# Running sums stored turned, every fourth piece of h in plain fp32, and a new interleaving in a fused eight-layer kernel

## What was changed

- Running sums: a second small product makes them turned (16 rows of 128 steps), VectorE copies them out, and they are stored in contiguous rows; after the spread ScalarE reads each head's 128 values side by side instead of every fourth.
- Experts of the wide layers: one piece in four (c = 0) is now held once, in fp32 (h_whole), and multiplied with the fp32 weights by one plain product; for it nothing is rounded, copied or subtracted. The other three are as before, hh always by ScalarE. The weights of c = 0 are no longer split. H_SLOTS goes from 6 to 5 and two slots for whole pieces are added.
- Some pairs of waits change places.
- FILL: the counts add up, by place, from 36 to 21 (Z), 19 to 22 (XT), 61 to 56 (TRANS), 8 to 6 (experts XT), 19 to 10 (choice), 3 to 1 (state XT), 4 to 3 (conv), 6 to 20 (mix) and 8 to 13 (gated). ORDER is new for all four engines.

```diff
-H_SLOTS = 6
+H_SLOTS, WHOLE_SLOTS = 5, 2
+WHOLE = (0,)
+SPLIT = (1, 2, 3)
...
+            if whole(l, g):
+                wait(eng, y_chunk, nth(WHOLE, m - WHOLE_SLOTS) + 1 if m >= WHOLE_SLOTS else env.moe_chunks(1))
+                nc.scalar.activation(h_whole[m % WHOLE_SLOTS][:, :], ps(env.h_bank[use]), ACT.Gelu,
+                                     bias=w.b1[l][:, g:g + 1]).then_inc(drained, 1)
+            else:
...
+                if split_h(l):
+                    nc.scalar.activation(hh[:, s % HR, :], ps(env.h_bank[use]), ACT.Gelu, bias=w.b1[l][:, g:g + 1])
+                nc.scalar.activation(h[:, slot(l, b, g), :], ps(env.h_bank[use]), ACT.Gelu,
+                                     bias=w.b1[l][:, g:g + 1]).then_inc(drained, 1)
...
-            if not high_on_act(g):
-                nc.vector.tensor_copy(hh[:, n % HR, :], h[:, n % HB, :]).then_inc(high_done, 1)
...
+            if whole(l, g):
+                eng.wait_ge(drained, env.h_use["chunk", l, b, g] + 1)
+                nc.tensor.matmul(y, w.w2_raw[l][:, e, c, :], h_whole[whole_before(l, b, g) % WHOLE_SLOTS][:, :],
+                                 start=c == 0, stop=c == HC - 1).then_inc(y_chunk, 1)
...
     def spread_sums(sp, b):
 
-        sp.wait_ge(cum_dve, b + 1)
-        sp.dma_start(sums_dram[b].rearrange("r (l h) -> l r h", h=HEADS), acum[:, b, :].rearrange("l (r h) -> l r h", h=HEADS))\
-            .then_inc(sums_stored, 16)
+        sp.wait_ge(sums_turned, b + 1)
+        sp.dma_start(sums_dram[b], acum_T[:, b, :]).then_inc(sums_stored, 16)
...
-            rows = sums_row[:, b, r, :].rearrange("p (l h) -> p h l", h=HEADS)
+            rows = sums_row[:, b, r, :].rearrange("p (h l) -> p h l", h=HEADS)
...
+            nc.vector.tensor_copy(acum_T[:, b, :], ps_small[0:RH, P:2 * P]).then_inc(sums_turned, 1)
...
+            nc.tensor.matmul(ps_small[0:RH, P:2 * P], dA[:, b, :], tri[:, :], start=True, stop=True)
             nc.tensor.matmul(ps_small[:, RH:2 * RH], tri[:, :], dA[:, b, :], start=True, stop=True)
...
-    "Z": [[12, 1], [12, 3], [1, 1], [1, 5]],
+    "Z": [[4, 0], [6, 0], [6, 4], [0, 1]],
...
-    "choice": [[7, 4], [8, 0], [0, 0]],
+    "choice": [[7, 0], [1, 0], [2, 0]],
...
-    "mix": [2, 0, 3, 0, 0, 1, 0, 0],
-    "gated": [0, 0, 0, 1, 1, 2, 4, 0],
+    "mix": [0, 1, 1, 6, 5, 1, 2, 4],
+    "gated": [0, 4, 1, 1, 4, 1, 2, 0],
```

More of the change, by code:

```diff
@@ L279, in dve @@
         if k == LOW:
+            eng.wait_ge(rows_split, 2 * i + 1)
             if b == 0 and l < 2:
@@ L426, in pe @@
             elif q == R - 1:
+                eng.wait_ge(pT_copied, n + 1)
                 for c in range(R):
@@ L492, in moe_layers, with nth, whole_before, slot @@
     split_h = lambda l: l > 0
[L493 to L499, removed]
+    whole = lambda l, g: split_h(l) and g % 4 in WHOLE
+    split_before = lambda l, b, g: (numbers(l, b)[3] - numbers(1, 0)[3]) // 4 * len(SPLIT) + sum(q % 4 in SPLIT for q in range(g))
+    def nth(kind, m):
+        q, r = divmod(m, len(kind))
+        return env.moe_chunks(1) + 4 * q + kind[r]
+    def whole_before(l, b, g):
+        return numbers(l, b)[3] - numbers(1, 0)[3] + g - split_before(l, b, g)
+    def slot(l, b, g):
+        return (split_before(l, b, g) if split_h(l) else numbers(l, b)[3] + g) % HB
     STATS, NORM, NORM2 = 0, 1, 2
@@ L543, in act @@
         if g is not None:
-            n, use = before + g, env.h_use["chunk", l, b, g]
+            n, use, e = before + g, env.h_use["chunk", l, b, g], g // HC
+            if split_h(l) and not whole(l, g):
+                wait(eng, h_split, split_before(l, b, g) - HB + 1)
             eng.wait_ge(h_ready, n + 1)
             if own_ln(l) and b == 0 and g % HC == 0:
[L547 to L555, removed]
+                eng.wait_ge(env.b1_ready, e + 1)
+            s, m = split_before(l, b, g), whole_before(l, b, g)
+            if whole(l, g):
[4 more added lines that the diff above has]
+                if split_h(l):
+                    wait(eng, y_chunk, nth(SPLIT, s - HR) + 1 if s >= HR else env.moe_chunks(1))
+                else:
+                    wait(eng, y_chunk, n - HB + 1)
+                if split_h(l):
+                    nc.scalar.activation(hh[:, s % HR, :], ps(env.h_bank[use]), ACT.Gelu, bias=w.b1[l][:, g:g + 1])
+                nc.scalar.activation(h[:, slot(l, b, g), :], ps(env.h_bank[use]), ACT.Gelu,
+                                     bias=w.b1[l][:, g:g + 1]).then_inc(drained, 1)
         if k == A + 2:
@@ L624, in dve @@
         g = chunk(l, k, 1)
[L625 to L628, removed]
+        if g is not None and split_h(l) and not whole(l, g):
+            s = split_before(l, b, g)
             eng.wait_ge(drained, env.h_use["chunk", l, b, g] + 1)
-            wait(eng, y_chunk, n - HR + 1)
-            if not high_on_act(g):
-                nc.vector.tensor_copy(hh[:, n % HR, :], h[:, n % HB, :]).then_inc(high_done, 1)
[L633 to L638, removed]
+            wait(eng, y_chunk, nth(SPLIT, s - HR) + 1 if s >= HR else 0)
+            nc.vector.tensor_tensor(hl[:, s % HR, :], h[:, slot(l, b, g), :], hh[:, s % HR, :].bitcast(F32), ALU.subtract)\
                 .then_inc(h_split, 1)
@@ L715, in pe @@
             y = ps(MOE_Y[y_n % 2])
[L716 to L720, removed]
+            if whole(l, g):
+                eng.wait_ge(drained, env.h_use["chunk", l, b, g] + 1)
+                nc.tensor.matmul(y, w.w2_raw[l][:, e, c, :], h_whole[whole_before(l, b, g) % WHOLE_SLOTS][:, :],
+                                 start=c == 0, stop=c == HC - 1).then_inc(y_chunk, 1)
+            elif split_h(l):
+                s = split_before(l, b, g)
+                eng.wait_ge(h_split, s + 1)
+                nc.tensor.matmul(y, w.w2h[l][:, e, c, :], hh[:, s % HR, :], start=c == 0, stop=False)
+                nc.tensor.matmul(y, w.w2h[l][:, e, c, :], hl[:, s % HR, :], start=False, stop=False)
+                nc.tensor.matmul(y, w.w2l[l][:, e, c, :], hh[:, s % HR, :], start=False, stop=c == HC - 1).then_inc(y_chunk, 1)
             else:
                 eng.wait_ge(drained, env.h_use["chunk", l, b, g] + 1)
-                nc.tensor.matmul(y, w.w2_raw[l][:, e, c, :], h[:, n % HB, :], start=c == 0, stop=c == HC - 1).then_inc(y_chunk, 1)
+                nc.tensor.matmul(y, w.w2_raw[l][:, e, c, :], h[:, slot(l, b, g), :], start=c == 0, stop=c == HC - 1).then_inc(y_chunk, 1)
         if k == A + 1:
@@ L926, in mamba_layer @@
     ps_y = [ps(n) for n in MAMBA_Y]
+    sums_turned = sem("sums_turned")
     sums_stored, sums_spread = sem("sums_stored"), [sem(f"sums_spread{r}") for r in range(R)]
@@ L1076, in exp_sums @@
                 wait(act, CTg_ready, m - 1)
-                nc.scalar.activation(grown[:, m % 2, :, :], sums_row[0:STATE, b, r, :].rearrange("p (l h) -> p h l", h=HEADS), ACT.Exp)\
+                nc.scalar.activation(grown[:, m % 2, :, :], sums_row[0:STATE, b, r, :].rearrange("p (h l) -> p h l", h=HEADS), ACT.Exp)\
                     .then_inc(grown_ready, 1)
@@ L1405, in act @@
         if l > 0:
-            nc.scalar.copy(w.w2h[l][:, e, :, :], w.w2_raw[l][:, e, :, :]).then_inc(high, 1)
+            nc.scalar.copy(w.w2h[l][:, e, SPLIT[0]:SPLIT[-1] + 1, :], w.w2_raw[l][:, e, SPLIT[0]:SPLIT[-1] + 1, :]).then_inc(high, 1)
     def pool(eng, l, e):
@@ L1417, in pool @@
             ins = nc.gpsimd.tensor_tensor(w.w1l[l][:, e, part], w.w1_raw[l][:, e, part], w.w1h[l][:, e, part].bitcast(F32), ALU.subtract)
-            if l > 0:
+            if l > 0 and c in SPLIT:
                 ins = nc.gpsimd.tensor_tensor(w.w2l[l][:, e, c, :], w.w2_raw[l][:, e, c, :], w.w2h[l][:, e, c, :].bitcast(F32),
@@ L1546, in build @@
         env.hh = sb("hh", [P, H_SLOTS, N], F32R)
+        env.h_whole = [sb(f"h_whole{k}", [P, N]) for k in range(WHOLE_SLOTS - 1)]
         env.X = sb("X", [P, B * N])
@@ L1689 @@
 FILL = {
-    "Z": [[12, 1], [12, 3], [1, 1], [1, 5]],
-    "XT": [[8, 2], [2, 1], [0, 0], [0, 6]],
-    "TRANS": [[[4, 7, 0, 0], [1, 0, 10, 5]], [[1, 1, 0, 2], [0, 1, 4, 1]], [[4, 3, 0, 2], [6, 2, 1, 2]], [[0, 1, 0, 0], [1, 2, 0, 0]]],
-    "experts XT": [[0, 5], [0, 0], [0, 3]],
-    "choice": [[7, 4], [8, 0], [0, 0]],
-    "state XT": [0, 3],
-    "conv": [0, 4],
-    "mix": [2, 0, 3, 0, 0, 1, 0, 0],
-    "gated": [0, 0, 0, 1, 1, 2, 4, 0],
+    "Z": [[4, 0], [6, 0], [6, 4], [0, 1]],
+    "XT": [[6, 1], [7, 0], [1, 0], [2, 5]],
+    "TRANS": [[[0, 4, 0, 2], [2, 0, 3, 0]], [[1, 5, 0, 1], [0, 1, 7, 3]], [[1, 3, 4, 5], [6, 1, 3, 0]], [[0, 1, 0, 0], [1, 2, 0, 0]]],
+    "experts XT": [[0, 5], [0, 0], [1, 0]],
+    "choice": [[7, 0], [1, 0], [2, 0]],
+    "state XT": [0, 1],
+    "conv": [0, 3],
+    "mix": [0, 1, 1, 6, 5, 1, 2, 4],
+    "gated": [0, 4, 1, 1, 4, 1, 2, 0],
 }
@@ L1703 @@
     "tensor": """
[L1704 to L1707, removed]
@@ new lines @@
+        gnn 0 1 9, gnn 0 0 13, gnn 0 1 10, gnn 0 0 14, gnn 0 1 11-12, mamba set-up 0 0 1, mamba xT 0 0, gnn 0 1 13, mamba dt 0 0,
```

(70 more changed lines are left out.)

124 lines of the change are left out of this document (29 added, 95 removed).

## The computation

```python
x = x + _L0_gnn_ref(_layernorm(x), adj, nodemask, W, a)       # graph attention, elu
x = x + _L0_ffn_ref(_layernorm(x), ...)                       # Mamba-2 block, chunks of 128
x = x + _L1_gnn_ref(_layernorm(x), adj, W, a)
x = x + _L1_ffn_ref(_layernorm(x), ...)                       # 8 experts, hidden 128
x = x + _L2_gnn_ref(_layernorm(x), adj, W, a)
x = x + _L2_ffn_ref(_layernorm(x), ...)                       # 8 experts, hidden 512
x = x + _L3_gnn_ref(_layernorm(x), adj, W, b, a)              # four heads
x = x + _L3_ffn_ref(_layernorm(x), ...)                       # own norm, 8 experts, hidden 512

# the experts (all are computed, the two chosen ones have weights)
for e in range(E):
    h = gelu(tokens @ w1[e] + b1[e])
    y = h @ w2[e] + b2[e]
    out = out + combine[:, e:e + 1] * y

# the decays inside a chunk of 128 steps of the Mamba block, 4 heads
A_cum = jnp.cumsum(dA, axis=-1)
Lmat = jnp.exp(segsum(dA))                                    # exp(A_cum[l] - A_cum[s]), l >= s
Y_off = jnp.einsum('bcln,bchpn,bhcl->bclhp', Cc, prevs, jnp.exp(A_cum))
```

## Baseline

| what | value |
|---|---|
| three runs | 506.1 us median (503.84, 506.1, 541.31) |
| the profiled execution | 500.09 us, span 498.0 us on the slowest core |
| spans of the eight cores | 489.1 to 498.0 us, mean clock 0.959 to 0.983 |
| busy on that core | PE 438.7 us, DVE 374.6, ACT 340.0, POOL 174.2 |
| copies to hh on VectorE (L632) | x32, 13.8 us, 433 ns each |
| zero products on TensorE (L67) | x176, 51.7 us, 407 ns each |
| grown from the spread sums on ScalarE (L1077), 64x512 | x6, 1124 ns each |
| store of the running sums | 8 KB, 2.5 us to landing |

### One profiled run, no edit

How to read it: one execution, slowest core, us unless ns; L and a number is a source line. 1 busy time by engine, 2 the same in 40 slices (tenths; PEclk the granted TensorE clock), 3 DMA queues, 4 the chain that set the end, 5 groups by cost and what they waited for, 6 DMA issues and landing times. The chain is left out here.

```text
span 498.0 us, 7894 instructions; the slowest of 8 cores (489.1 to 498.0 us)
## 1 busy us (share of the span) xinstructions
PE 438.7 (88%) x2424; PEld 319.6 (64%) x2424; DVE 374.6 (75%) x947; ACT 340.0 (68%) x644; POOL 174.2 (35%) x286
## 2 busy tenths in 40 slices
PE   3889899898799787769999999897868889999995
PEld 1477566565476453647787778675645668778883
DVE  3785556644766889786898899889699848897885
ACT  1477788742563344759887788996767997768872
POOL 5426155633123433642140035603836952300000
PEclk9999979757899999999999999999999999999999
DMA  7730203000831441000410244131000031003110
GB/s 193 202 86 6 85 0 86 1 2 0 247 90 37 128 135 47 1 2 5 124 42 3 86 128 124 47 83 44 2 1 1 11 100 42 22 3 107 42 43 21
DMA packets 31673, 30.20 MB, mean 61 GB/s; under 512 B 6240, under 2 KB 21344, under 8 KB 31632
## 3 DMA queue, kind: packets, MB, share of 16 engines
q1 hardware_dynamic: 31632, 29.71, 20.3%
HBM read 29.06 MB, written 0.64 MB: 60 GB/s over the span
## 5 line engine op out<-in xcount | busy, mean ns | idle before, releaser
L554 ACT ACTIVATE m_h<-bank,m_b 128x512 f32<-128x512 f32 x144 | 97.8, 689 | 16.4 <-PE bank L708 14.3
L638 DVE TENSOR_TENSOR hl<-m_h,hh 128x512 fp32r<-128x512 f32 x128 | 89.4, 707 | 25.3 <-ACT m_h L554 24.5
L553 ACT ACTIVATE hh<-bank,m_b 128x512 fp32r<-128x512 f32 x96 | 66.4, 692 | 28.0 <-DVE hl L638 13.3
L67 PE MATMUL bank<-zero_tile 128*128 128x512 bf16 x176 | 51.7, 407 | 12.2 <-DVE g_z_least L301 6.6
L706 PE MATMUL bank<-m_xh,w1h 128*128 128x512 f32 x128 | 53.7, 420 | 3.7 <-ACT m_h L554 3.5
L718 PE MATMUL bank<-hh,w2h 128*128 128x512 f32 x128 | 51.8, 404 | 3.0 <-DVE hl L638 2.9
L708 PE MATMUL bank<-m_xh,w1l 128*128 128x512 f32 x128 | 50.7, 396 | 0.0
L720 PE MATMUL bank<-hh,w2l 128*128 128x512 f32 x128 | 50.5, 394 | 0.0
L719 PE MATMUL bank<-hl,w2h 128*128 128x512 f32 x128 | 50.4, 394 | 0.0
L707 PE MATMUL bank<-m_xl,w1h 128*128 128x512 f32 x128 | 50.2, 392 | 0.0
L216 ACT COPY probT<-bank 128x512 f32<-128x512 f32 x56 | 32.7, 584 | 24.4 <-PE bank L413 24.1
(11 more groups left out here) (236 smaller groups left out, 941.7 us busy)
## 6 DMA issues: line engine op xcount, KB each, us to landing
m_w_rows<-expert_weights SPq DMA_DIRECT2D x48, 256.0 KB, 3.4
w_raw<-in_L_ffn_W SPq DMA_DIRECT2D x32, 256.0 KB, 4.0
probT<-in_adj SPq DMA_DIRECT2D x2, 1024.0 KB, 10.4
probT<-decay_sums SPq DMA_DIRECT2D x8, 256.0 KB, 4.9
w_tap<-in_L_ffn_conv_w SPq DMA_DIRECT2D x4, 192.0 KB, 4.7
X<-in_x SPq DMA_DIRECT2D x2, 256.0 KB, 4.7
f_w_raw<-in_L_ffn_w SPq DMA_DIRECT2D x8, 64.0 KB, 2.1
f_w<-in_L_ffn_w SPq DMA_DIRECT2D x8, 64.0 KB, 2.2
```

The lines of the kernel that those rows point to most:

```text
L67: nc.tensor.matmul(env.ps(bank), env.zero_tile[:, :], env.zero_tile[:, :].unsqueeze(1).to_broadcast([P, N // P, P]), start=True, stop=True)
L553: nc.scalar.activation(hh[:, n % HR, :], ps(env.h_bank[use]), ACT.Gelu, bias=w.b1[l][:, g:g + 1])
L554: nc.scalar.activation(h[:, n % HB, :], ps(env.h_bank[use]), ACT.Gelu, bias=w.b1[l][:, g:g + 1]).then_inc(drained, 1)
L638: nc.vector.tensor_tensor(hl[:, n % HR, :], h[:, n % HB, :], hh[:, n % HR, :].bitcast(F32), ALU.subtract)\
```

## On the chip

Run time went down by 2.9%.

The changed kernel takes 488.7 us in the median of four runs (488.13 to 490.21), the kernel before 504.97 us beside it (500.54 to 541.31). One of the four runs of the kernel before, 541.31 us, was a slow one and is not in the ratio, which is 0.971, interval 0.964 to 0.978: 2.9% faster, 14.5 us between their means. The spans of the eight cores are 481.3 to 486.4 us, where they were 489.1 to 498.0.

What follows compares the result with a forecast made beforehand. TensorE was taken to bound most of the wide experts, VectorE the last attention layer's stretch, Mamba a mixed chain. Experts -1, Mamba sums -4, zero products -2, clock -3, order -1: -11 us, about 495 us, range 485 to 504.

Steps and rivals of the forecast that it cites:

- Contiguous sums: Mamba: ScalarE's strided reads become contiguous, 521 to 288 ns, perhaps -10 us of ScalarE, half on the path: -4 us.
- Plain fp32 pieces: Experts: 32 whole pieces by one plain product, 0.86 us of TensorE against 0.70; near zero in all, -1 us.
- the two terms between them: Experts: TensorE +5 us where it bounds; VectorE 36 us less, one sixth counted, beside the attention layers, -6 us.
- Clock: Zero products, mainly Mamba: -2 us for twelve fewer in all, -3 us for TensorE's clock staying up.
- the term of 1 us: Whole kernel: the new order of steps, said to be impossible to price, set at -1 us.
- The way to the other side: Clock gains nothing or falls elsewhere, TensorE pays 5 us in the experts, VectorE's relief is idle: about 508 us.

## Looking back

### Why the prediction came out right, and which of its steps did not

The time forecast was 495 us (range 485 to 504), from 506, an expected gain of 11 us; measured were 488.7 us, 2.9% faster or 14.5 us by the comparable runs, 9.6 us on the median core. The direction and the range held. That they did is in good part luck: the forecast put 10 of its 11 us on the parts of the change and 1 us on the new order, but with all the parts in the order of before the kernel gained nothing.

**Main cause.** The gain is that of the new order of the steps in the first 190 us, together with the contiguous sums and the Mamba block's zero products. With all other parts of the change and the order of before the kernel took 501.9 us against 501.9, ratio 1.002. In the new order the ratio was 0.971 with all parts, 0.987 (0.974 to 1.000) without the contiguous sums, with an interval that touches that of the whole change (0.964 to 0.978) but 4.8 us of it seen at the end of Mamba, and 0.990 (0.986 to 0.994) without the Mamba block's zero products. Without the plain fp32 pieces it was 0.989 (0.985 to 0.994), but that kernel lost its time in the wide experts and was as early as the changed one up to the end of the small experts (185.0 against 185.9 us). Of the parts only the sums gave much by themselves in the order of before (0.983, from few runs). The median core's 9.6 us are made by the end of the small experts (195.4 to 185.9 us); the wide experts and the attention layers among them took 295.2 us before and 295.1 after. What the new order gives without the other parts was not tried.

**Contiguous sums: about the right gain, from sizes that were off.** The forecast had ScalarE's strided reads fall from 521 to 288 ns, by the pass of a cast of the same shape, some 10 us with the reads for grown, and counted half as on the path: 4 us after the extra product and copy. They fell to 393 ns (32 times 0.13 us, 4.1 us in all) and those of grown from 1124 to 624 ns (3.0 us). So ScalarE lost 7 us, not 10. With this part alone Mamba ended 5.8 us earlier and nearly all of it, 5.6 us, reached the end. Not all of it is ScalarE's shorter reads: for one graph the store landed in 1.3 us instead of 2.5 and the spread in 4.1 instead of 5.2, and ScalarE's wait for the spread, 0.5 to 3.9 us on the eight cores (in the median 1.7), was gone on seven of them. That wait was no term of the forecast. The cast was the wrong yardstick: it has no bias tile. The Trainium skill, ScalarE: Activation LUTs, in the section "What ACT_TABLE_LOAD costs", gives an activation 186 ns + 0.833 ns per element and about 93 ns more for each operand of one value per partition, which makes an estimate of 386 ns for 128 elements with a bias tile; the trace's 393 ns agrees. That a stride of four fp32 values costs at all (+128 ns for 128 elements, +500 ns for 512, about 1 ns an element) fits the Trainium skill, Advanced Engine Details and Errata, section "SBUF Cachelines", which says that a read pays when every access goes to another 16-byte line.

**Plain fp32 pieces: the price and the end near zero were right, the two terms between them not.** The forecast priced one piece at 0.86 us against 0.70, which the trace after repeats, and took -1 us for TensorE's 5 us more and one sixth of VectorE's 36 us less. With the pieces alone in the order of before neither shows: the wide part took 295.0 to 295.9 us on cores 4 to 7, before 295.2 to 296.0 on all eight; the 298.2 to 299.6 us on cores 0 to 3 stood there with the contiguous sums alone too. From 360 to 390 us, beside the attention layers, VectorE of core 4 was as busy as before (28.53 against 28.40 us), so the 6 us that the forecast took there did not come; from 230 to 270 us, where it had 6 us less to do, TensorE had no idle time. In the new order, splitting the plain pieces made the wide part some 8 us longer, and ScalarE waited 7.0 us instead of 2.0 between 270 and 340 us for VectorE's subtractions; but that kernel also gave ScalarE 32 passes more. New order and pieces together left the wide part where it was (0.1 us).

**Clock: the step that failed.** The forecast gave the zero products a part of their own, -3 us for the clock and -2 us for the twelve fewer in all. Put into the kernel before alone, the 19 more zero products of the Mamba block raised the clock from 80 to 100 us from a range of 0.73 to 0.89 over the cores to one of 0.91 to 1.00, and the time stayed (ratio 1.004); with the sums they raised it again and Mamba ended at 113.7 us against 113.9 without them. In the new order they are worth 6.3 us at the end of Mamba (117.8 against 111.5) and the clock is 1.00 on all eight cores from 80 to 120 us. There is no price of a zero product apart from the order. The 31 products removed elsewhere were not tried by themselves. With the order of before and all parts, the first attention layer ended at 54.9 us and the clock from 60 to 80 us was 0.83 to 0.91 on seven cores; with only the sums and Mamba's zero products it ended at 53.5 us, the clock there was 1.00 on all, and Mamba ended 5.1 us earlier. The wide part, too, was 2 to 4 us longer than before with all parts in the order of before, and not with the plain pieces alone. That both are the removed products' doing is likely and not isolated.

**Order: the term of 1 us was the one that decides.** It was said to be impossible to price and set at -1 us. Taking it away raised the ratio from 0.971 to 1.002: 5.1 us at the end of the first attention layer, 7.3 us at the end of Mamba, 3.2 us in the wide part, 11 us at the end of the median core and 13 us on the slowest. Which of its many exchanges matter stays open.

**The way to the other side**, a kernel of 508 us because the clock gains nothing, TensorE pays 5 us and VectorE's relief is idle, is what the order of before shows in part: the clock of the slowest core was at 0.83 twice and VectorE's relief was idle, but TensorE's 5 us did not show with the pieces alone, and the time came out at 1.002 and no worse. That the contiguous sums made up for the rest fits their 5.8 us, and is argued only.

### What to carry to other kernels

When a change comes with a fixed order of steps made for it, its parts can't be priced one by one: here they added up to nothing in the old order and to 2.9% in the new. A part that such an order can't do without need not be one that gains: without the plain pieces the new order lost 8 us in the wide part, with them it was level with the kernel before. Read the stage ends on every core, not only the busy sums, for they show at once that the gain lay in the first 190 us, and which differences stand on some cores only. A clock that is raised in one stretch is no gain in itself: the same 19 zero products brought nothing in one order and 6.3 us in the other. And a stride of 16 bytes in a ScalarE operand was worth removing: 7 us of ScalarE's time.

### What the runs showed of the hardware

- A strided fp32 read on ScalarE: 521 against 393 ns for 128 elements, 1124 against 624 ns for 512, with four values' distance against one; 530 and 1136 ns with the stride put back into the changed kernel.
- A plain fp32 product of 128x128 by 128x512 held TensorE for 0.86 us; three fp32r products of that shape took 0.70 us, 0.23 us from start to start.
- On the slowest core of the kernel before TensorE was busy for 3.24 us of the five from 90 us, and the clock was 0.50 in the five after them and the 15 after those:

```profile
90.00:95.00 5.00, 3.24 (x28) 2.47 (x27) 3.67 (x9) 3.62 (x11) 2.95 (x5) 0.96 0.00 0
95.00:100.00 5.00, 5.00 (x21) 2.92 (x18) 2.57 (x7) 3.83 (x10) 3.24 (x4) 0.50 0.00 0
```

- The low clock moved rather than went: without the contiguous sums it was 0.74 to 0.83 from 60 to 80 us and 1.00 from 80 to 120; with zero products alone in the kernel before it was 0.91 to 1.00 at 80 to 100 us and 0.74 to 0.91 at 100 to 120. In the changed kernel it is 1.00 from 80 to 120 us and 0.86 to 1.00 from 40 to 60, where the kernel before has 0.95 to 1.00.
- The kernel before lost different amounts of clock on different cores from 100 to 120 us (0.52 to 1.00), and its spans were 489.1 to 498.0 us; with 1.00 on all eight they were 481.3 to 486.4.
